# A vision network on eight cores: stores of two chunks at once, and attention weights made one stage earlier

## The chip, the cores and the metric

The kernel runs on one Trainium2 chip, as one program on 8 NeuronCores. Each core works on its own part of a batch of four images and no core waits for another. The metric is device microseconds (us) of the slowest core. The profile shown is of one execution, on the slowest core of that execution (core 4).

## The reference

The network has several layers; the change is in the first one, a windowed attention on feature maps of 192 channels and 56x56 points. What matters here of it:

```python
xn = batchnorm(x)                          # statistics over all four images
qkv = einsum('bchw,oc->bohw', xn, qkv_w) + qkv_b     # 576 channels: q, k, v
# attention logits of every point: a 7x7 convolution of [q, k] of a head
# with dm_w (49 outputs, 64 inputs, 7x7) plus dm_b and rel_bias
attn = softmax(conv7x7(qk, dm_w) + dm_b + rel_bias)  # 49 neighbours
out = sum over the 49 neighbours of attn * v
```

After it come a projection and an MLP, a gating layer, a second attention, a state-space scan and an output layer. They fill the rest of the time and are not touched.

## The kernel before, in words

`network` calls the stages one after the other. Each stage allocates its buffers and semaphores and ends with a barrier of all engines (L117); the next starts from nothing but what lies in DRAM. The first two stages are the ones that matter.

**Stage A, `batchnorm_qkv`.** SP loads the four images in six pieces (`a_seen`), VectorE (DVE) takes their statistics (L281), and from these come a scale `a_sc` and a shift `a_sh` per channel (L306 to L313). DVE folds the scale into the weights (`a_wf`, L315 and L316); ScalarE (ACT) rounds them (L251) and DVE forms the rest (L325), so that a product in full precision is three products of rounded halves (`product`, L94). TensorE (PE) multiplies the raw weights `a_wt` by the shift: twelve small products (L355 to L360) that give the bias. The images of this core (`a_x`) are cut into 7 chunks of 8 rows. For each chunk ACT rounds the input (`round_x`, L247), DVE forms the rest (`cut_x`, L329), and PE makes 9 result groups of 448 columns (numbered n = 9 s + j for chunk s, group j) in 8 PSUM banks. Groups of even n are copied out by ACT (L265), of odd n by DVE (L344), into one of three buffers `a_out` of one chunk each, whose rows are 62 points wide (56 and a margin of zeros). From there the chunk goes to the DRAM tensor `qkvp`: 12 stores per chunk (L199), six issued by SP and six by ACT, of 248 or 124 KB, each as soon as its group is copied out. In DRAM a store writes, for each of its 128 or 64 channels, one contiguous run of 8 rows x 62 points x 4 bytes = 1984 bytes. GpSimd (POOL) writes the margins above and below from `a_zero` (L233, six DMAs), in runs of 3 rows, 744 bytes. At the end SP and ACT wait until all their stores have landed.

**Stage B, `window_attention`.** It runs over 12 heads. For a head, SP loads q and k (`b_qk`, four DMAs, L575). DVE makes the inputs of the convolution from them, in a form that needs fewer products: `fourths`, `ones`, `steps`, `twos`, `zeros`, `ends` write `b_cut` (L1056 to L1106). ACT rounds them (`b_cuth`, L847) and POOL forms the rest (`b_cutl`, L629). The weights must go through the same form once: SP and ACT load the 7x7 weights in 14 DMAs (`b_band<-in_dm_wT`, L565), DVE combines the taps (`unit_weights`, `double_weights`, `other_weights`, L1006 to L1044, 26 instructions on 128x392) into 13 weights, ACT rounds each (L839) and POOL forms the rest of each (L624); both parts stay in `b_wdm`. On DVE the three groups of weight instructions stand between the input instructions of head 0, on ACT and POOL between their rounding of inputs.

PE runs the convolution of a head as seven groups a = 0 to 6 of 4 or 8 slots (L94, `b_pc<-b_cuth,b_wdm`). Group 0 waits for the first four weights and the first inputs, group 2 for eight weights and the second inputs, group 4 for the third inputs. DVE and ACT join the groups into logits (L1118 to L1156). The first group of the next head waits until DVE's `first` (L1151) has read the last groups. The order of every engine is written out by a loop over slots; no planner chooses it.

Of the kernel before, what the change touches and what calls it, by code (L numbers as in the profile page):

```python
# [119 lines left out]
def batchnorm_qkv(nc, x_all, x, gamma, beta, qkv_wT, qkv_b, ident, qkvp):  # L120

    with ExitStack() as ctx:
# [6 lines left out]
        seen = [sb(f"a_seen{i}", [128, N]) for i in range(RING)]  # L129
        wt = sb("a_wt", [128, 3, 3 * C])  # L130
# [17 lines left out]
        out = [sb(f"a_out{i}", [128, 9, 8, PW]) for i in range(OB)]  # L148
# [23 lines left out]
        first_stored = [sem(f"a_first_stored{i}") for i in range(OB)]  # L172
        second_stored = [sem(f"a_second_stored{i}") for i in range(OB)]
# [12 lines left out]
        def store(eng, n, i, stored):  # L186
            s, j = divmod(n, 9)
            q, c = divmod(s, NCH)
            b = 2 * q + i
            rows = slice(3 + 8 * c, 11 + 8 * c)  # L190
            half = lo if i == 0 else hi
            pieces = {i: ((0, 0, 128, slice(0, 128)),), 2 + i: ((0, 128, 64, lo), (1, 0, 64, hi)), 4 + i: ((1, 64, 128, slice(0, 128)),),
                      6 + i: ((2, 0, 128, slice(0, 128)),), 8: ((2, 128, 64, half),)}
            for t, c0, channels, p in pieces.get(j, ()):
                if n % 2:
                    eng.wait_ge(odd_out, odds(n + 1))
                else:
                    eng.wait_ge(even_out, evens(n + 1))
                eng.dma_start(qkvp[t, b * C + c0:b * C + c0 + channels, rows, :].rearrange("p h w -> p (h w)"),  # L199
                              out[s % OB][p, j, :, :].rearrange("p h w -> p (h w)")).then_inc(stored[s % OB], 16)  # L200

        @block.sync
        def _(sp):
# [7 lines left out]
            for n in range(9 * STEPS):  # L211
                store(sp, n, 0, first_stored)
            for o in range(OB):
                sp.wait_ge(first_stored[o], 16 * 6 * len(range(o, STEPS, OB)))

        @block.gpsimd
        def _(p):
# [8 lines left out]
            for i in range(OB):  # L226
                p.memset(out[i][:, :, :, :], 0.0).then_inc(zero_set, 1)
            p.wait_ge(x_loaded[NCH - 1], 16)
            p.wait_ge(zero_set, 1)
            for t in range(3):  # L230
                for r in (0, PW - 3):
                    dst = qkvp[t].rearrange("(n p) h w -> p n (h w)", p=128)[:, :, r * PW:(r + 3) * PW]
                    p.dma_start(dst, zero[:, :, :]).then_inc(border_stored, 16)  # L233
            p.wait_ge(border_stored, 16 * 6)

        @block.scalar
        def _(a):
            a.dma_start(swap[:, lo], ident[:, hi]).then_inc(swap_loaded, 16)
            a.dma_start(swap[:, hi], ident[:, lo]).then_inc(swap_loaded, 16)
            a.wait_ge(merged, 9)  # L240
            a.activation(std[:, :], var[:, :], ACT.Sqrt, bias=EPS).then_inc(std_done, 1)

# [9 lines left out]
            round_x(0)  # L252
            a.wait_ge(bias_step, 3)
            a.wait_ge(zero_set, 1 + OB)
            for s in range(STEPS):
                if s + 1 < STEPS:
                    round_x(s + 1)
                if s >= OB:
                    a.wait_ge(first_stored[s % OB], 16 * 6 * (s // OB))
                    a.wait_ge(second_stored[s % OB], 16 * 6 * (s // OB))  # L260
                for j in range(9):
                    n = 9 * s + j
                    if n % 2 == 0:
# [12 lines left out]
        def _(v):
            for n in range(3 * STAT_PAIRS):
# [39 lines left out]
            v.wait_ge(bias_summed, 1)  # L317
            v.tensor_tensor(bias[:, :], ps[1][:, 0:5], qb[:, :], ALU.add).then_inc(bias_step, 1)
# [3 lines left out]
            v.wait_ge(folded, 6)  # L322
# [4 lines left out]
            def cut_x(s):  # L327
                v.wait_ge(x_rounded, s + 1)
                v.tensor_tensor(rounded(x_lo[s % 2][:, :, :]), xs[:, :, s * CH:(s + 1) * CH], x_hi[s % 2][:, :, :], ALU.subtract).then_inc(x_cut, 1)  # L329

            cut_x(0)
            v.wait_ge(bias_step, 3)
            v.wait_ge(zero_set, 1 + OB)
            for s in range(STEPS):
                if s + 1 < STEPS:
                    cut_x(s + 1)
                if s >= OB:
                    v.wait_ge(first_stored[s % OB], 16 * 6 * (s // OB))
                    v.wait_ge(second_stored[s % OB], 16 * 6 * (s // OB))
                for j in range(9):  # L340
                    n = 9 * s + j
                    if n % 2:
                        v.wait_ge(projected, n + 1)
                        v.tensor_scalar(out[s % OB][:, j, :, 3:3 + W], ps[n % 8][:, 0:CH].rearrange("p (h w) -> p h w", w=W),  # L344
                                        bias[:, j // 2:j // 2 + 1], None, ALU.add).then_inc(odd_out, 1)

        @block.tensor
        def _(pe):
# [3 lines left out]
            pe.wait_ge(par_loaded, 16 * 6)  # L352
            pe.wait_ge(scaled, 4)
            for j in range(4):
                pe.matmul(ps[1][:, j:j + 1], wt[:, 0, 128 * j:128 * j + 128], sh[:, 0:1], start=True, stop=False)  # L355
                pe.matmul(ps[1][:, j:j + 1], wt[lo, 1, 128 * j:128 * j + 128], sh[lo, 1:2], start=False, stop=True)
            pe.matmul(ps[1][lo, 4:5], wt[:, 0, 512:576], sh[:, 0:1], start=True, stop=False)
            pe.matmul(ps[1][lo, 4:5], wt[lo, 1, 512:576], sh[lo, 1:2], start=False, stop=True)
            pe.matmul(ps[1][hi, 4:5], wt[:, 2, 512:576], sh[:, 2:3], start=True, stop=False)
            pe.matmul(ps[1][hi, 4:5], wt[hi, 1, 512:576], sh[hi, 1:2], start=False, stop=True).then_inc(bias_summed, 1)  # L360
            pe.wait_ge(w_cut, 3)
            pe.wait_ge(bias_step, 1)
# [9 lines left out]
            for s in range(STEPS):  # L372
# [22 lines left out]
def window_attention(nc, qkvp, dm_wT, dm_b, rel_bias, sel, onehot, ident, att):  # L395

    with ExitStack() as ctx:
# [3 lines left out]
        wdm_hi, wdm_lo = (sb(f"b_wdm{i}", [128, 13, 4, M2]) for i in range(2))  # L401
# [49 lines left out]
        weights_rounded = sem("b_weights_rounded")  # L451
        weights_cut = sem("b_weights_cut")
# [51 lines left out]
        flat = spare[:, :, :, :, :, :, :].rearrange("p d c t r a i -> p (d c t r a i)")  # L504
        raw = flat[:, 0:28 * M2].rearrange("p (k a b) -> p k a b", k=7, a=4)
        tap = lambda k: raw[:, k, :, :].rearrange("p a b -> p (a b)")
        whole = values_turned[:, :, :].rearrange("p j c -> p (j c)")

        def put(k):

            if k in (6, 12):
                return tap(3 if k == 6 else 6)
            i = WEIGHT_ORDER.index(k)
            return whole[:, 4 * M2 * i:4 * M2 * i + 4 * M2] if i < 9 else flat[:, 4 * M2 * (i + 4):4 * M2 * (i + 5)]

# [3 lines left out]

        def flat_weight(t, k):  # L520
            return t[:, k, :, :].rearrange("p a b -> p (a b)")
# [41 lines left out]
        def load_taps(eng, s, r, p0, d0, n, loaded):  # L563
            for i in range(n):
                eng.dma_start(raw[64 * s:64 * s + 64, :, p0 + i, TAPS * r:TAPS * r + TAPS], dm_wT[:, d0 + 2 * i, :, :]).then_inc(loaded, 16)  # L565

        @block.sync
        def _(sp):
# [22 lines left out]
            with nc.allow_non_contiguous_dma(reason="rows of one parity; weights, once"):  # L591
                load_head(0)
                sp.wait_ge(cleared, 3)
                load_taps(sp, 0, 0, 0, 0, 4, raw_first)
                load_taps(sp, 1, 0, 0, 1, 3, raw_first)
# [19 lines left out]
        def _(p):  # L615
            p.memset(flat[:, 14 * M2:28 * M2], 0.0).then_inc(cleared, 1)
# [3 lines left out]
            def cut_weights(i0, i1):  # L620
                for i in range(i0, i1):
                    k = WEIGHT_ORDER[i]
                    p.wait_ge(weights_rounded, i + 1)
                    p.tensor_tensor(rounded(flat_weight(wdm_lo, k)), put(k), flat_weight(wdm_hi, k), ALU.subtract).then_inc(weights_cut, 1)  # L624
# [7 lines left out]
            cut_weights(0, 4)  # L632
            cut_weights(4, 8)
            cut_inputs(1)
            cut_weights(8, 13)
# [3709 lines left out]
```

## Time and profile before

| what | value |
|---|---|
| median of the runs | 2214.27 us (two runs: 2209.26 and 2219.28) |
| the profiled execution | 2212.33 us, of which the span from first to last instruction is 2210.5 us |
| spans of the eight cores | 2190.1 to 2210.5 us |
| busy share of the span: PE, DVE, ACT, POOL | 80%, 68%, 44%, 25% |

The span is read as a sequence of stages: stage A takes the first 152 us, stage B goes on from there. Shares over the whole span say little about either; each is read from its own windows. Lines (L199) are those of the kernel before.

### The profile page before, as it was taken

The page shows a single profiled execution, that of the slowest core. Times are in us where ns is not written, and L with a number is a line of the kernel's source. Part 1 is how long each engine was busy: PE and PEld are TensorE (multiplying, and loading weights), DVE is VectorE, ACT ScalarE, POOL GpSimd, SP SyncE. Part 2 cuts the span into 40 slices and gives each one's busy share as a digit, 9 for nine tenths or more (in the row PEclk, how much of TensorE's full clock was granted, in tenths as well). Part 3 has the DMA queues.
Part 4 walks back from the last instruction along what each step waited for, and adds up shares of the span by engine and source line. Part 5 has one row for each costly group of instructions (what it writes and reads, how often), then busy time and mean ns, then how long its engine had stood idle before and what let it go on. Part 6 is the DMA issues. An engine that isn't in the chain of part 4 may idle for free. (4 is left out here: it accounts for less than half of the span.)

```text
span 2210.5 us, 33742 instructions; the slowest of 8 cores (2190.1 to 2210.5 us)
## 1 busy us (share of the span) xinstructions
PE 1764.3 (80%) x13605; PEld 1089.7 (49%) x13605; DVE 1502.5 (68%) x1930; ACT 974.1 (44%) x1617; POOL 557.2 (25%) x411
## 2 busy tenths in 40 slices
PE   1944799999999985999787676778877995778885
PEld 1523688777777764666433553333333431333231
DVE  5429878887887853566443786742886565999783
ACT  1312266666666663232221353125541445776662
POOL 3007244454444400000302221330000002333440
PEclk9976788999999998899878898889989897798688
DMA  8992121112122002341214441320001124000003
GB/s 283 187 164 54 18 58 26 27 27 62 29 36 53 9 9 72 103 126 46 86 63 146 132 154 44 136 75 0 0 13 41 72 79 105 1 1 1 15 1 100
DMA packets 134620, 146.68 MB, mean 66 GB/s; under 512 B 77440, under 2 KB 127212, under 8 KB 133696
## 3 DMA queue, kind: packets, MB, share of 16 engines
q1 hardware_dynamic: 117136, 112.69, 19.0%
q0 software_dynamic: 6160, 19.99, 3.2%
q10 hardware_dynamic: 11168, 11.84, 2.8%
q8 instruction: 108, 1.77, 0.3%
q14 instruction: 48, 0.39, 0.1%
HBM read 89.78 MB, written 54.69 MB: 65 GB/s over the span
## 5 line engine op out<-in xcount | busy, mean ns | idle before, releaser
L94 PE MATMUL b_pc<-b_cuth,b_wdm 128*98 128x392 f32 x1248 | 417.7, 374 | 76.0 <-POOL b_wdm L624 47.4
L629 POOL TENSOR_TENSOR b_cutl<-b_cut,b_cuth 128x868 fp32r<-128x868 f32 x72 | 255.4, 3568 | 339.6 <-ACT b_cuth L847 339.6
L94 PEld LDWEIGHTS b_pc<-b_cuth,b_wdm 128*98 128x98 f32 x1248 | 217.1, 174 | 104.3 <-POOL b_wdm L624 59.8
L94 PE MATMUL b_pc<-b_cutl,b_wdm 128*98 128x392 f32 x624 | 222.1, 356 | 0.0
L902 ACT ACTIVATE b_band<-b_psel 124x392 f32<-124x392 f32 x320 | 141.6, 497 | 72.9 <-PE b_psel L753 69.0
L3959 DVE TENSOR_TENSOR_SCAN s_h<-s_da,s_h,s_pb 128x448 f32<-128x448 f32 (+1 forms) x126 | 134.5, 1109 | 0.5
L3998 POOL TENSOR_TENSOR s_dt<-s_dt,s_dtu 128x448 f32<-128x448 f32 x50 | 56.6, 1133 | 307.6 <-ACT s_dtu L3865 239.3
L875 ACT ACTIVATE b_at<-b_pbt 128x448 bf16<-128x448 bf16 x162 | 79.4, 547 | 77.2 <-PE b_pbt L730 77.2
L753 PE MATMUL b_psel<-b_at,b_sel 128*124 128x196 bf16 x704 | 100.3, 259 | 15.2 <-ACT b_band L902 12.5
L94 PEld LDWEIGHTS b_pc<-b_cutl,b_wdm 128*98 128x98 f32 x624 | 109.8, 176 | 5.1
L3759 PE MATMUL s_pd<-s_dtt,s_wd 48*128 48x448 f32 x100 | 83.6, 925 | 34.4 <-DVE s_dt L3979 17.6
L3941 DVE TENSOR_TENSOR s_pb<-s_dtu,s_pb 128x896 f32<-128x896 f32 (+1 forms) x75 | 79.8, 1064 | 34.6 <-PE s_pb L3779 34.2
L1648 ACT ACTIVATE c_hid<-c_ph,c_vec 128x448 f32<-128x448 f32 x84 | 50.0, 632 | 119.3 <-PE c_ph L94 119.2
L3143 DVE SCALAR_TENSOR_TENSOR j_zc<-j_zt,kept_vec,j_zc 128x896 f32<-128x896 f32 x88 | 91.0, 1102 | 8.5 <-ACT j_zt L3084 8.5
L753 PEld LDWEIGHTS b_psel<-b_at,b_sel 128*124 128x124 bf16 x704 | 76.0, 139 | 40.5 <-ACT b_band L902 28.0
L770 PE MATMUL b_po<-b_band,b_vt 124*32 124x112 f32 x2464 | 94.7, 278 | 0.8 <-issue 0.8
L3877 ACT ACTIVATE s_da<-s_dt,s_vec 128x448 f32<-128x448 f32 (+1 forms) x150 | 89.7, 646 | 4.1 <-POOL s_dt L3998 3.4
L94 PE MATMUL c_ph<-c_xah,c_w 128*128 128x448 f32 (+1 forms) x336 | 83.5, 394 | 4.1 <-DVE c_xal L1659 4.1
L847 ACT ACTIVATE b_cuth<-b_cut 128x868 fp32r<-128x868 f32 x72 | 63.8, 939 | 52.1 <-DVE b_cut L1069 32.3
L770 PEld LDWEIGHTS b_po<-b_band,b_vt 124*32 124x32 f32 x2464 | 71.3, 113 | 25.1 <-issue 24.5
L2662 PE MATMUL e_pc<-e_at,e_diag 128*128 128x448 f32 x144 | 56.5, 555 | 23.8 <-ACT e_at L2690 23.8
L94 PE MATMUL a_ps<-a_xhi,a_wf 128*128 128x448 f32 (+1 forms) x224 | 63.2, 419 | 4.1 <-DVE a_xlo L329 4.1
(717 smaller groups left out, 4193.5 us busy)
## 6 DMA issues: line engine op xcount, KB each, us to landing
b_qk<-mid_qkvp SPq DMA_DIRECT2D x48, 240.2 KB
a_seen<-in_x_all SPq DMA_DIRECT2D x6, 1568.0 KB, 14.9
d_vt<-mid_vd SPq DMA_DIRECT2D x60, 96.0 KB
mid_qkvp<-a_out SPq DMA_DIRECT2D x21, 248.0 KB, 10.3
mid_qkvp<-a_out ACTq DMA_DIRECT2D x21, 248.0 KB, 10.0
a_x<-in_x SPq DMA_DIRECT2D x7, 672.0 KB, 16.4
c_ain<-mid_att SPq DMA_DIRECT2D x7, 672.0 KB
c_xin<-in_x SPq DMA_DIRECT2D x7, 672.0 KB
```

Source lines behind the costliest of these rows:

```text
L94: mm = pe.matmul(dst, rounded(w[a]), rounded(x[b]), start=start and i == 0, stop=stop and i == 2)
L629: p.tensor_tensor(rounded(cut_lo[n % 2][:, c0:c1]), cut[n % 2][:, c0:c1], cut_hi[n % 2][:, c0:c1], ALU.subtract).then_inc(inputs_cut, 1)
L753: mm = pe.matmul(selection(h, x)[0:124, sl, (c - c0) * 196:(c - c0) * 196 + 196], selt[:, sl, c, :], at[:, dp, c, 28 * hf:28 * hf + 28, :] ...
L770: mm = pe.matmul(pO[32 * g:32 * g + 32, 112 * s:112 * s + 112], vt[:, 14 * hf + 4 * s + g + d, 32 * (h % 4):32 * (h % 4) + 32], band_part( ...
L847: a.activation(rounded(cut_hi[n % 2][:, c0:c1]), cut[n % 2][:, c0:c1], ACT.Copy).then_inc(inputs_rounded, 1)
L875: last = a.activation(at[:, dp, :, 8 * q:8 * q + 8, :], bank[:, 448 * dp:448 * dp + 448].rearrange("p (n c i) -> p c n i", c=CL, i=NI), AC ...
L902: a.activation(band_part(h, hf, 2 * dp + sl)[:, c0:c0 + 2, :, :, :, :].rearrange("p c t r a i -> p (c t r a i)"), selection(h, x)[0:124, s ...
L3143: v.scalar_tensor_tensor(dst, src, gw[:, t, k:k + 1], dst, ALU.mult, ALU.add).then_inc(tap_done, 1)
L3759: pe.matmul(img(pD[:, 0, 0:CH]), wd[:, k, 128 * u:128 * u + 128], src, start=True, stop=True).then_inc(step_done, 1)
L3877: last = a.activation(da[j % 4][:, e, 0:n], dt[g % RING][:, 0:n], ACT.Exp, scale=al[:, at:at + 1])
L3941: v.tensor_tensor(b, dtu[g % RING][:, 0:n].rearrange("p (o n) -> p o n", o=1).broadcast_to([128, 2, n]), b, ALU.mult).then_inc(b_used, 1)
L3959: v.tensor_tensor_scan(along(h[j % 4][:, e, 0:n]), along(da[j % 4][:, e, 0:n]), along(pB[j % 2][:, e, 0:n]), state, ALU.mult, ALU.add).the ...
```

## The change

Three things are done.

First, in stage A an output buffer holds two chunks (16 rows), there are two of them instead of three, and stores wait for the second chunk of a pair: a store then writes runs of 16 x 62 x 4 = 3968 bytes. The seventh chunk is stored alone. There are 48 stores of results instead of 84, with the same bytes. The second buffer lies over `a_seen`, so its margin is cleared only after the statistics; only the margins are cleared now. The wait for a free buffer is split in thirds of the nine groups.

Second, the weights of the convolution are made in stage A. They arrive in one DMA, already laid out (`taps_laid`, `in_dm_taps`), issued by POOL after the bias products. DVE combines them between its copies of chunks 3, 4, 5 and after the last copy of chunk 6, in parts of `a_x` that are used up; ACT rounds them ahead of the last group of chunks 4 and 5 and after its last stores, POOL forms the rest. Stage B loses the 14 DMAs, the clearing of `b_band`, the 26 DVE instructions, 13 of ACT and 13 of POOL, and the waits for them.

Third, the twelve bias products go behind the first two pairs of result groups of chunk 0; ACT rounds the first chunk before the statistics are done, and DVE forms its rest ahead of that of the weights.

```diff
-        STAT_PAIRS, OB, RING = SAMPLES // 2, 3, 3
+        STAT_PAIRS, OB, RING = SAMPLES // 2, 2, 3
...
-        out = [sb(f"a_out{i}", [128, 9, 8, PW]) for i in range(OB)]
+        out = [sb("a_out", [128, 9, 16, PW])[:, :, :, :], area[:, 0:LAID].rearrange("p (j h w) -> p j h w", j=9, h=16)]
...
+        closes = lambda s: s % 2 == 1 or s == STEPS - 1
+        place = lambda s, j: out[s // 2 % OB][:, j, 8 * (s % 2):8 * (s % 2) + 8, 3:3 + W]
...
-                eng.dma_start(qkvp[t, b * C + c0:b * C + c0 + channels, rows, :].rearrange("p h w -> p (h w)"),
-                              out[s % OB][p, j, :, :].rearrange("p h w -> p (h w)")).then_inc(stored[s % OB], 16)
+                eng.dma_start(qkvp[t, i * C + c0:i * C + c0 + channels, first:first + rows, :].rearrange("p h w -> p (h w)"),
+                              out[g % OB][p, j, 0:rows, :].rearrange("p h w -> p (h w)")).then_inc(stored[g % OB][j // 3], 16)
...
+            p.wait_ge(bias_summed, 1)
+            p.dma_start(area[:, LAID:LAID + 28 * M2], taps).then_inc(raw_loaded, 16)
+            for i, k in enumerate(MADE):
+                p.wait_ge(weights_rounded, i + 1)
+                p.tensor_tensor(rounded(flat_weight(wdm_lo, k)), put(k), flat_weight(wdm_hi, k), ALU.subtract).then_inc(weights_cut, 1)
...
+            round_x(0)
+            a.wait_ge(merged, 9)
+            a.activation(std[:, :], var[:, :], ACT.Sqrt, bias=EPS).then_inc(std_done, 1)
...
+                    if j == 8 and 4 <= s < 6:
+                        round_weights(4 * (s - 4), 4 * (s - 3))
+                    if s % 2 == 0 and s // 2 >= OB and j % 3 == 0:
+                        a.wait_ge(first_stored[s // 2 % OB][j // 3], 16 * IN_THIRD[0][j // 3] * (s // 2 // OB))
+                        a.wait_ge(second_stored[s // 2 % OB][j // 3], 16 * IN_THIRD[1][j // 3] * (s // 2 // OB))
...
+            store(a, STEPS - 1, 8, 1, second_stored)
+            round_weights(8, 13)
...
+                    if (s, j) == (3, 2):
+                        unit_sums()
+                    if (s, j) == (3, 7):
+                        unit_weights()
+                    if (s, j) == (4, 5):
+                        double_sums()
+                    if (s, j) == (5, 2):
+                        double_weights()
...
+            other_weights()
...
+                    if s == 0 and j == 2:
+                        biases()
+                    if s == 0 and j == 3:
+                        pe.wait_ge(bias_step, 1)
...
             fourths(0)
             ones(0)
-            unit_weights()
             steps(0)
-            double_weights()
             twos(0)
-            other_weights()
...
+def taps_laid(w):
+
+    import numpy as np
+    laid = np.zeros((2, 64, 7, 4, 2, TAPS), w.dtype)
+    for half, r, at, n, first in ((0, 0, 0, 4, 0), (1, 0, 0, 3, 1), (1, 1, 0, 4, 0), (0, 1, 1, 3, 1)):
+        laid[half, :, :, at:at + n, r] = w[:, first::2].transpose(0, 2, 1, 3)
+    return laid.reshape(128, 28 * M2)
```

`unit_sums`, `unit_weights`, `double_sums`, `double_weights` and `other_weights` are the 26 instructions of before on the same 128x392 tiles, with waits until PE has finished the chunks whose input they overwrite.

What PE finds in its row at the start of chunk 0. Before, the bias products (`a_ps<-a_sh,a_wt`) stand ahead of the first products of chunk 0 (`a_xhi,a_wf`):

```order
L357 MATMUL a_ps<-a_sh,a_wt 64x1
L358 MATMUL a_ps<-a_sh,a_wt 64x1
L359 MATMUL a_ps<-a_sh,a_wt 64x1
L360 MATMUL a_ps<-a_sh,a_wt 64x1
L94 MATMUL a_ps<-a_xhi,a_wf 128x448
L94 MATMUL a_ps<-a_xlo,a_wf 128x448
```

Now, on PE, at the end of the second pair of groups (n = 2 and 3) of chunk 0; `a_wt` lies inside `a_seen` here, so it shows under that name:

```order
L94 MATMUL a_ps<-a_xhi,a_wf 128x448 x2
L94 MATMUL a_ps<-a_xlo,a_wf 128x448
L94 MATMUL a_ps<-a_xhi,a_wf 128x448
L468 MATMUL a_ps<-a_sh,a_seen 128x1
L469 MATMUL a_ps<-a_sh,a_seen 128x1
```

The twelve bias products moved from ahead of the first product to behind the 24th.

What SP finds in its row from the loads of stage A on, before:

```order
L210 DMA a_x<-in_x 128x3x448 x7
L199 DMA mid_qkvp<-a_out 128x496
L199 DMA mid_qkvp<-a_out 64x496 x2
L199 DMA mid_qkvp<-a_out 128x496 x2
L199 DMA mid_qkvp<-a_out 64x496
```

And now, on SP, at the same place:

```order
L238 DMA a_x<-in_x 128x3x448 x7
L212 DMA mid_qkvp<-a_out 128x992
L212 DMA mid_qkvp<-a_out 64x992 x2
L212 DMA mid_qkvp<-a_out 128x992 x2
L212 DMA mid_qkvp<-a_out 64x992
```

The first six stores now carry chunks 0 and 1 together and come when chunk 1 is copied out; four such groups follow instead of seven.

What DVE finds in its row at the start of stage B, from the last input of `ones(0)` to the start of `steps(0)`, before:

```order
L1071 TENSOR_TENSOR b_cut<-b_dq 128x434
L1072 TENSOR_TENSOR b_cut<-b_dq 128x434
L1006 TENSOR_TENSOR b_band<-b_band 128x392
L1007 TENSOR_TENSOR b_band<-b_band 128x392
L1008 TENSOR_TENSOR b_band<-b_band 128x392
L1009 TENSOR_SCALAR b_band<-b_band 128x392
L1011 TENSOR_SCALAR b_band<-b_band 128x392
L1012 TENSOR_SCALAR b_band<-b_band 128x392
L1014 SCALAR_TENSOR_TENSOR b_vt<-b_band 128x392
L1015 SCALAR_TENSOR_TENSOR b_vt<-b_band 128x392
L1016 SCALAR_TENSOR_TENSOR b_vt<-b_band 128x392
L1017 SCALAR_TENSOR_TENSOR b_vt<-b_band 128x392
```

And now, on DVE, from the same inputs on through `steps(0)` to `twos(0)`:

```order
L1084 TENSOR_TENSOR b_cut<-b_dq 128x434
L1085 TENSOR_TENSOR b_cut<-b_dq 128x434
L1096 TENSOR_TENSOR b_dq<-b_qk 128x960
L1096 TENSOR_TENSOR b_dq<-b_qk 128x900
L1104 SCALAR_TENSOR_TENSOR b_dp<-b_dq 128x16x56
```

The weight instructions are gone from between the inputs of head 0; `steps(0)` follows `ones(0)` at once.

## Rows read from the trace of the kernel before

**Rows 1.** Stage A by windows: length, busy time (instructions) by engine, clock, DMA, GB/s.

```profile
core 4: us, PE busy (x) PEld busy (x) DVE busy (x) ACT busy (x) POOL busy (x), PEclk, DMA share, GB/s
58.00:62.00 4.00, 4.00 (x13) 2.69 (x13) 0.99 (x2) 0.64 (x1) 0.00 (x0) 1.00 1.04 124
70.00:136.00 66.00, 66.00 (x340) 39.07 (x336) 25.57 (x32) 23.63 (x32) 0.00 (x0) 1.00 1.07 197
136.00:146.00 10.00, 0.31 (x2) 0.00 (x0) 0.00 (x0) 0.64 (x1) 0.00 (x0) 0.77 1.01 190
146.00:152.00 6.00, 0.00 (x0) 0.00 (x0) 0.00 (x0) 0.00 (x0) 0.04 (x1) 0.50 0.15 37
```

**Rows 2.** Stage B, SP and DVE in order of time.

```profile
151.95 3.62 SPq L575 DMA_DIRECT2D b_qk<-mid_qkvp  x4
182.84 56.88 SPq L575 DMA_DIRECT2D b_qk<-mid_qkvp  x8
...
163.57 2.16 DVE L1056 SCALAR_TENSOR_TENSOR b_dp<-b_qk 128x960 f32<-128x960 f32 x2 [10.04 <-DMA b_qk<-mid_qkvp]
...
207.94 3.62 DVE L1056 SCALAR_TENSOR_TENSOR b_dp<-b_qk 128x960 f32<-128x960 f32 x2
...
217.28 0.56 DVE L1126 TENSOR_TENSOR b_p<-b_two,b_pc 98x392 f32<-98x392 f32 x1 [0.25 <-PE b_pc L94]
...
227.57 0.57 DVE L1143 SCALAR_TENSOR_TENSOR b_one<-b_p,b_one 98x392 f32<-98x392 f32 x1 [3.83 <-ACT b_m L918]
...
241.23 0.87 DVE L1151 TENSOR_TENSOR b_lg<-b_pc,b_one 98x392 f32<-98x392 f32 x1
```

**Rows 3.** Stage B, PE in order of time: where it had waited.

```profile
183.68 0.65 PE L94 MATMUL b_pc<-b_cuth,b_wdm 128*98 128x392 f32 x1 [47.38 <-POOL b_wdm L624]
...
205.09 0.62 PE L94 MATMUL b_pc<-b_cuth,b_wdm 128*98 128x392 f32 x1 [10.06 <-ACT b_one L860]
...
222.34 0.62 PE L94 MATMUL b_pc<-b_cuth,b_wdm 128*98 128x392 f32 x1 [5.16 <-issue]
...
242.25 0.62 PE L94 MATMUL b_pc<-b_cuth,b_wdm 128*98 128x392 f32 x1 [6.52 <-DVE b_lg L1151]
```

**Rows 4.** Start of chunk 0, all engines in order of time.

```profile
47.78 0.56 PE L355 MATMUL a_ps<-a_sh,a_wt 128*128 128x1 f32 x2 [2.65 <-DVE a_sh L313]
...
48.90 0.41 DVE L316 TENSOR_SCALAR a_wf<-a_wt,a_sc 128x384 f32<-128x384 f32 x1
...
52.76 0.37 PE L360 MATMUL a_ps<-a_sh,a_wt 64*64 64x1 f32 x2
...
53.50 2.08 DVE L325 TENSOR_TENSOR a_wf<-a_wf 128x576 fp32r<-128x576 f32 x3
...
55.50 3.01 DVE L329 TENSOR_TENSOR a_xlo<-a_x,a_xhi 128x1344 fp32r<-128x1344 f32 x2
...
57.19 0.71 PE L94 MATMUL a_ps<-a_xhi,a_wf 128*128 128x448 f32 x1 [4.06 <-DVE a_xlo L329]
```

**Rows 5.** Stores in order of time, SP, ACT, DVE: start, length, idle before.

```profile
60.77 76.71 SPq L199 DMA_DIRECT2D mid_qkvp<-a_out  x42
...
136.36 1.15 ACTq L199 DMA_DIRECT2D mid_qkvp<-a_out  x2
...
74.08 1.27 DVE L344 TENSOR_SCALAR a_out<-a_ps,a_bias 128x448 f32<-128x448 f32 x2
```

**Rows 6.** DMA view of 58 to 62 us: the queue that had packets.

```profile
q0 software_dynamic: 131, 0.50, 103.7%
```

**Rows 7.** DVE's weight instructions in stage B (those that touch `b_band`).

```profile
163.50:204.30 40.80, 0.00 (x0) 0.00 (x0) 20.83 (x26) 1.60 (x4) 0.22 (x1) 0.63 0.43 80
```

**Rows 8.** POOL: the first inputs' rest, and nine weights' rest with min/median/max ns.

```profile
170.29 5.66 POOL L629 TENSOR_TENSOR b_cutl<-b_cut,b_cuth 128x868 fp32r<-128x868 f32 x2 [13.64 <-ACT b_cuth L847]
...
L624 POOL TENSOR_TENSOR b_wdm<-b_vt,b_wdm x9: 1187/1353/1944, 177.4 to 202.9; 128x392 fp32r<-128x392 f32 x9
```

**Rows 9.** Head 1's load of q and k, by windows.

```profile
184.00:191.00 7.00, 7.00 (x27) 6.19 (x27) 6.93 (x12) 2.02 (x4) 3.80 (x3) 0.62 0.84 142
191.00:193.00 2.00, 2.00 (x13) 1.83 (x12) 2.00 (x2) 0.00 (x0) 2.00 (x2) 1.00 0.00 0
```

More of the change, by code:

```diff
@@ L171, in batchnorm_qkv @@
         odd_out = sem("a_odd_out")
[L172 to L173 removed]
+        first_stored = [[sem(f"a_first_stored{i}{third}") for third in range(3)] for i in range(OB)]
+        second_stored = [[sem(f"a_second_stored{i}{third}") for third in range(3)] for i in range(OB)]
+        IN_THIRD = ((3, 1, 2), (1, 3, 2))
+        raw_loaded = sem("a_raw_loaded")
+        weight_step = sem("a_weight_step")
+        weight_ready = sem("a_weight_ready")
+        weights_rounded = sem("a_weights_rounded")
+        weights_cut = sem("a_weights_cut")
+        MADE = (7, 8, 0, 1, 9, 10, 2, 3, 4, 5, 11, 6, 12)
+        raw = area[:, LAID:LAID + 28 * M2].rearrange("p (k a b) -> p k a b", k=7, a=4)
         block = ctx.enter_context(nc.Block())
@@ L184, in odds, with store @@
             return n // 2
[L186 to L190, printed above, removed]
+        NG = (NCH + 1) // 2
+        closes = lambda s: s % 2 == 1 or s == STEPS - 1
+        place = lambda s, j: out[s // 2 % OB][:, j, 8 * (s % 2):8 * (s % 2) + 8, 3:3 + W]
+        def store(eng, s, j, i, stored):
+            g = s // 2
+            first, rows = 3 + 16 * g, 8 * (s % 2 + 1)
             half = lo if i == 0 else hi
@@ L210, in _ @@
                 sp.dma_start(xs[:, :, c * CH:(c + 1) * CH], xv[0, :, :, c * CH:(c + 1) * CH]).then_inc(x_loaded[c], 16)
-            for n in range(9 * STEPS):
-                store(sp, n, 0, first_stored)
+            for s in range(STEPS):
+                for j in range(9):
+                    if closes(s):
+                        store(sp, s, j, 0, first_stored)
             for o in range(OB):
-                sp.wait_ge(first_stored[o], 16 * 6 * len(range(o, STEPS, OB)))
+                for third in range(3):
+                    sp.wait_ge(first_stored[o][third], 16 * IN_THIRD[0][third] * len(range(o, NG, OB)))
         @block.gpsimd
@@ L226, in _ @@
             for i in range(OB):
-                p.memset(out[i][:, :, :, :], 0.0).then_inc(zero_set, 1)
+                if i == OB - 1:
+                    p.wait_ge(seen_done, 3 * STAT_PAIRS)
+                for x in (0, PW - 3):
+                    last = p.memset(out[i][:, :, :, x:x + 3], 0.0)
+                last.then_inc(zero_set, 1)
             p.wait_ge(x_loaded[NCH - 1], 16)
@@ L251, in _, with round_weights @@
                 a.activation(rounded(wf_hi[:, t, :]), wf[:, t, :], ACT.Copy).then_inc(w_rounded, 1)
-            round_x(0)
+            def round_weights(i0, i1):
+                for i in range(i0, i1):
+                    k = MADE[i]
+                    a.wait_ge(weight_ready, i + 1)
+                    a.activation(rounded(flat_weight(wdm_hi, k)), put(k), ACT.Copy).then_inc(weights_rounded, 1)
             a.wait_ge(bias_step, 3)
@@ L316, in _ @@
                 v.tensor_scalar(wf[:, t, C:], wt[:, t, C:], sc[:, t:t + 1], None, ALU.mult).then_inc(folded, 1)
+            cut_x(0)
+            for t in range(3):
+                v.wait_ge(w_rounded, t + 1)
+                v.tensor_tensor(rounded(wf_lo[:, t, :]), wf[:, t, :], wf_hi[:, t, :], ALU.subtract).then_inc(w_cut, 1)
             v.wait_ge(bias_summed, 1)
-            v.tensor_tensor(bias[:, :], ps[1][:, 0:5], qb[:, :], ALU.add).then_inc(bias_step, 1)
+            v.tensor_tensor(bias[:, :], ps[7][:, 0:5], qb[:, :], ALU.add).then_inc(bias_step, 1)
             v.wait_ge(bias_step, 1)
@@ L829, in _ @@
         def _(a):
-            a.wait_ge(cleared, 3)
-            with nc.allow_non_contiguous_dma(reason="weights, once"):
-                load_taps(a, 1, 1, 0, 0, 4, raw_second)
-                load_taps(a, 0, 1, 1, 1, 3, raw_second)
-            def round_weights(i0, i1):
-                for i in range(i0, i1):
-                    k = WEIGHT_ORDER[i]
-                    a.wait_ge(weight_ready, i + 1)
-                    a.activation(rounded(flat_weight(wdm_hi, k)), put(k), ACT.Copy).then_inc(weights_rounded, 1)
             def round_inputs(n):
```

236 lines of the change are left out of this document (102 added, 134 removed).

## The prediction

> **What bounds the kernel now.** Shares over the whole span mix some ten stages, so I read the two stages that the change touches, first by windows, then each engine in order of time. In stage A two things are full at once [rows 1]: PE is busy 66.0 of 66 us from 70 to 136 us, and the DMA engines stand at 1.07 of their time while they move 197 GB/s. PE ends first: from 136 to 146 us no engine computes and the stores still run at 190 GB/s. Then the queues drain, and stage B issues its first load at 151.95 us [rows 2]. So the end of stage A is set by the stores, some 10 us behind PE.
>
> In stage B, DVE sets the pace of head 0. It starts at 163.57 us, when q and k have landed, and from there to `first` at 241.23 us it idles only 0.25 + 3.83 us [rows 2]. PE waits meanwhile: for the weights' rest, then three more times for hand-offs from ACT, POOL and DVE [rows 3]. The next head's convolution starts 1.0 us after `first`, at 242.25 us. Whatever brings that moment forward brings the end of the kernel forward, since the later heads follow in a fixed order.
>
> **The bias products.** Before, PE's first product waits for DVE's rest of the input until 57.19 us, with the bias products behind it [rows 4]. Now DVE goes from the folds (48.90 + 0.41 = 49.3 us) to one rest of the input (half of 3.01) and the rest of the weights (2.08): 52.9 us, and PE can start at 53.0, 4.2 us earlier. But the twelve bias products, 5.35 us from 47.78 to 53.13, ran in time in which PE was waiting; now they stand in the stream of a PE that is full. Bounds: 4.2 us gained if they cost nothing, 1.2 lost if they cost what their row shows. I take that row: PE's train is 1.2 us later. ACT's early rounding of the first chunk lies ahead of its wait for the statistics, where it was idle.
>
> **The stores.** They carry 16.0 MB (7 chunks of 6 x 248 + 6 x 124 KB, 2.286 MB each). At 197 GB/s that is 81.2 us, ended at 146, so they were in effect running from 64.8 us, 4.0 after the first issue at 60.77 [rows 5]; in between the margin's stores had the queues [rows 1, 6]. Now the first store waits for the first copy of chunk 1, 74.08 + 0.64 = 74.7 us, with PE's delay 75.9, and the bytes flow 0 to 4 us later, say 2: 77.9 us. The stores thus begin 13 us later, into queues that were already full, and the question is how much faster 3968-byte runs go.
>
> The trace has two lengths of run under a full load: 744 bytes at 124 GB/s and 1984 bytes at 197 [rows 1]. Per run that is 6.0 and 10.1 ns of the core's DMA time, so 3.28 ns for each further 1000 bytes and some 3.6 ns fixed. By that line 3968 bytes take 16.6 ns: 239 GB/s. The ends are 197 (no gain) and the case that stores are no longer the limit at all. I take 239, an estimate from the two rows.
>
> Then, with 4.57 MB (19.1 us) for a pair and a chunk every 11 us: first pair 77.9 to 97.0; second from 99.9 to 119.0; third from 121.9 to 141.0; the seventh chunk, in old runs at 197, 11.6 us, to 152.6. That is **6.6 us later** than 146 (13.1 later at 197 throughout). The buffers come free in time: chunk 4 is first copied at about 107 us and chunk 6 at about 129, after 97 and 119.
>
> The trace makes the rate depend on the length of a run far beyond what the Trainium skill states (DMA: Bandwidth & Descriptors, "Why small descriptors are slow (HBM only)"): a fixed overhead of about 3 bus cycles a packet against one cycle per 32 bytes. By that, 744 and 1984 bytes would differ by some 8%, where the rows differ by 59%, and doubling 1984 bytes would give about 2%; its result is the first rival below.
>
> **The weights in stage A.** From 70 to 136 us DVE is idle 40 of 66 us, ACT 42 and POOL all of it [rows 1]; 20 of the 26 DVE instructions (15 us or so at the row's mean, 20.83 / 26 = 0.8 us [rows 7]) and the rounding go into these gaps. They stand ahead of copies on DVE and ACT, and PE waits for copies; but eight banks let a copy be some 8 us late, and no burst is longer than six instructions, 5 us. So I cost them at nothing; without that cover it would be 15 us of a full PE. The last six DVE instructions and five roundings follow the last copy at 136.36 + 1.2, and POOL's five rests, 1.19 to 1.94 us each [rows 8], end between 146.5 and 150. That is ahead of the stores at 152.6. It is a floor too: stage A cannot end more than about 3 us earlier than now, however fast the stores are. The weights' single load should run before 77.9 us, between the margins and the results.
>
> **Stage B.** Without the 14 loads beside them, q and k of head 0 should land as those of head 1 do: issued from 182.84, all in by 191 us [rows 2, 9], where head 0 took 11.6 us until DVE started. I take 8.8: **2.8 us earlier** (2 to 3.4).
>
> DVE's way to `first` was 77.7 us, of which 20.83 were weight instructions [rows 7] and 4.1 idle: 52.8 us of other work. What is late next? PE's group 0 needs only the inputs' rest, 175.95 [rows 8] instead of 183.68. From 183.68 to 242.25 PE worked about 37 us beside its waits, and 12.4 + 37 = 49 us after DVE's start, so DVE's 52.8 still ends last. DVE may idle up to 4 us as before; and it gets some time back where POOL no longer cuts weights beside it (the same two instructions took 2.16 us at 163.57 and 3.62 at 207.94 [rows 2]). I take 53.7: **24 us gained** (20.8 to 27).
>
> **The sum.** +6.6 - 2.8 - 24 = -20.2 us, from 2212.3 us (the profiled execution) to 2192.1. The median of the runs lies 1.9 above that execution, so 2194.
>
> **Rivals.** *The stores get no faster.* For it: the DMA share of 1.07 says that the engines are full, and a full engine may move bytes, not runs. Against: the 744-byte rows. Stage A ends 13.1 us later, the sum is -13.7, 2200.5. The Trainium skill's rule above (DMA: Bandwidth & Descriptors, "Why small descriptors are slow (HBM only)") would have it so, within its 2%.
>
> *The stores cease to be the limit.* If long runs also relieve the memory, the weights' last step sets the end of stage A, 3 us earlier than now: -29.8, 2184.5.
>
> *Head 0 gains only what its first group gains.* If PE and its hand-offs, not DVE, are the next limit, as the three short waits in [rows 3] could mean, the gain there is 183.68 - 175.95 = 7.7: +6.6 - 2.8 - 7.7 = -3.9, 2210.
>
> *The long runs are slower.* The margin's packets held 0.50 MB / 131 = 3.8 KB each [rows 6] and had the lowest rate, 124 GB/s; if that came from the size of what an engine moves at one time and not from the 744-byte runs, a pair takes 36.9 us and stage A's stores end at 77.9 + 3 x 36.9 + 11.6 = 200.2, 54 us later: +27.4, **2242**, slower than before. It decides from the point where the stores end 26.8 us later, 16.0 MB in 94.9 us: below 169 GB/s.
>
> **How the numbers follow.** The forecast has 0.48, no faster stores 0.28, no limit by stores 0.12, the small gain 0.07, the slower runs 0.05. The range reaches from the fast end (-3 - 3.4 - 27 = -33) nearly to the small gain: 2182 to 2208. A change of 2% is 44 us, about what a measurement of this kernel can tell from none; no case but a mixture of mishaps reaches it: 0.02 faster, 0.96 within, 0.02 slower.
>
> **What would show it.** In the profile after: 3968-byte stores at 230 to 250 GB/s in 80 to 140 us; PE full from its start at 53 us to 138; stage B's first load at about 158 us; DVE there without weights, `first` some 54 us after its start; head 1 at about 221 us. It is wrong if PE stalls in chunks 4 to 6 for a buffer or a copy, if the rate of long runs lies near 197 or above 280, or if head 0 waits for something that hid behind the weights.

## The result, and the profile after

The changed kernel takes 2190.29 us (median of 11 runs) against 2218.99 (10 runs of the kernel before), 28.7 us less; the ratio is **0.986, 95% interval 0.9834 to 0.9886**, some 31 us. The ratio leaves out executions in which the cores of a die run at a lower granted clock (one of 2298.6 us here, 0.79 to 0.81 on cores 0 to 3 beside 0.89 to 0.90 on the others), the medians do not. Forecast were 2194 us, and 2192.1 for the profiled execution, which took 2188.1.

The slowest core of a profile is another one in each run, so the stages are compared by medians over the eight cores. "Last copy" is the start of ACT's last copy of a result group, "first load" SP's first load of stage B, "start" DVE's first instruction there, `first` the operation of that name in head 0, all in us:

| kernel | last copy | first load | load to start | start to `first` | `first` | ratio to before |
|---|---|---|---|---|---|---|
| before | 136.1 | 152.0 | 11.1 | 77.6 | 240.5 | 1 |
| changed | 137.2 | 152.0 | 8.7 | 54.6 | 215.5 | 0.986 |

So 25.0 us are won by `first`: none at the end of stage A, 2.4 in the load, 23 in head 0. Stage A of the changed kernel by windows (its slowest core, core 1):

```profile
core 1: us, PE busy (x) PEld busy (x) DVE busy (x) ACT busy (x) POOL busy (x), PEclk, DMA share, GB/s
80.00:92.00 12.00, 12.00 (x64) 7.01 (x62) 4.90 (x6) 4.24 (x6) 0.00 (x0) 1.00 1.02 273
92.00:104.00 12.00, 12.00 (x63) 7.19 (x63) 6.68 (x11) 4.56 (x7) 0.00 (x0) 1.00 0.47 154
104.00:116.00 12.00, 12.00 (x62) 6.71 (x60) 8.78 (x16) 5.72 (x10) 0.79 (x1) 1.00 0.99 264
116.00:128.00 12.00, 12.00 (x63) 6.99 (x59) 7.55 (x12) 6.41 (x11) 4.31 (x6) 1.00 0.50 153
128.00:140.00 12.00, 10.45 (x55) 6.03 (x53) 5.41 (x11) 3.58 (x7) 2.87 (x3) 1.00 1.04 248
```

Where [rows 1] had 197 GB/s at a share of 1.07 throughout, a pair now runs at 264 to 273 (259 in the mean of the cores, 80 to 92 us) and leaves the queues half idle until the next pair. PE is still full. What the faster pairs gain, their later start and the late last chunk take back. The end of the stage, us by us, first before (core 4), then changed (core 1):

```profile
146.00:147.00 1.00, 0.00 (x0) 0.00 (x0) 0.00 (x0) 0.00 (x0) 0.00 (x0) 0.50 0.49 103
148.00:149.00 1.00, 0.00 (x0) 0.00 (x0) 0.00 (x0) 0.00 (x0) 0.00 (x0) 0.50 0.13 38
150.00:151.00 1.00, 0.00 (x0) 0.00 (x0) 0.00 (x0) 0.00 (x0) 0.00 (x0) 0.50 0.02 6
```

```profile
146.00:147.00 1.00, 0.00 (x0) 0.00 (x0) 0.00 (x0) 0.00 (x0) 0.00 (x0) 0.50 1.11 266
148.00:149.00 1.00, 0.00 (x0) 0.00 (x0) 0.00 (x0) 0.00 (x0) 0.00 (x0) 0.50 0.58 189
149.00:150.00 1.00, 0.00 (x0) 0.00 (x0) 0.00 (x0) 0.00 (x0) 0.00 (x0) 0.50 0.06 22
```

Before, the stores did not end at 146: on core 4 they ran on, at a DMA share down to 0.13, to 150. ACT's last store of each, with the us from issue to landing (issued at 137.0 before, at 139.2 in the changed kernel, whose second buffer shows as `a_seen`):

```profile
mid_qkvp<-a_out ACTq DMA_DIRECT2D x1, 124.0 KB, 13.9
...
mid_qkvp<-a_seen ACTq DMA_DIRECT2D x1, 124.0 KB, 10.9
```

In the median of the cores the last store landed at 150.9 us before and lands at 150.8 now: the end of stage A has not moved.

Stage B of the changed kernel, SP and DVE in order of time (core 1), which answers to [rows 2]:

```profile
151.34 3.95 SPq L666 DMA_DIRECT2D b_qk<-mid_qkvp  x4
...
160.14 2.16 DVE L1069 SCALAR_TENSOR_TENSOR b_dp<-b_qk 128x960 f32<-128x960 f32 x2 [8.64 <-DMA b_qk<-mid_qkvp]
...
166.95 5.75 DVE L1096 TENSOR_TENSOR b_dq<-b_qk 128x960 f32<-128x960 f32 x2
...
178.69 4.04 DVE L1182 TENSOR_SCALAR b_mapb<-b_rel,b_dmb 128x6 f32<-128x6 f32 x2
...
186.35 5.71 DVE L1069 SCALAR_TENSOR_TENSOR b_dp<-b_qk 128x960 f32<-128x960 f32 x2
...
200.45 0.56 DVE L1139 TENSOR_TENSOR b_p<-b_two,b_pc 98x392 f32<-98x392 f32 x1 [2.96 <-PE b_pc L94]
...
218.43 0.87 DVE L1164 TENSOR_TENSOR b_lg<-b_pc,b_one 98x392 f32<-98x392 f32 x1
```

Here `first` comes 58.3 us after the start; so it does on core 5, while the other six cores take 54.3 to 54.6. Core 4, for one (DVE, and POOL's second and third inputs' rests):

```profile
179.69 2.11 DVE L1182 TENSOR_SCALAR b_mapb<-b_rel,b_dmb 128x6 f32<-128x6 f32 x2
...
185.44 5.62 DVE L1069 SCALAR_TENSOR_TENSOR b_dp<-b_qk 128x960 f32<-128x960 f32 x2
...
215.70 0.88 DVE L1164 TENSOR_TENSOR b_lg<-b_pc,b_one 98x392 f32<-98x392 f32 x1
...
178.52 14.52 POOL L711 TENSOR_TENSOR b_cutl<-b_cut,b_cuth 128x868 fp32r<-128x868 f32 x4 [5.80 <-ACT b_cuth L913]
```

Steps (L1096) and the next head's fourths (L1069) take 5.6 to 5.8 us, and the bias map (L1182) 2.1 to 4.0, while POOL forms rests beside them (fourths took 2.16 us at 160.14, with POOL idle). On cores 1 and 5 the bias map took 2 us more than elsewhere. So DVE's `b_m` (L1132), which comes after it and for which PE waits, was 2 us later; and PE, idle for 5.07 us until then, went on at a granted clock of 0.50 (core 1, PE in order of time, then a window), so that DVE then waited 2.96 us for PE at 200.45:

```profile
193.06 0.65 PE L94 MATMUL b_pc<-b_cuth,b_wdm 128*98 128x392 f32 x1 [5.07 <-DVE b_m L1132]
```

```profile
193.00:199.00 6.00, 5.94 (x18) 5.25 (x19) 4.49 (x7) 0.00 (x0) 0.00 (x0) 0.50 0.00 0
```

### The profile page after: what moved, and what is told of

Same layout as the page of the kernel before. It is cut to its first block and busy times, and to the rows that moved or that the text cites. A ratio compares the mean times of both kernels' runs of the same rounds, so it can differ in the third digit from the quotient of the medians.

```text
span 2186.3 us, 33727 instructions; the slowest of 8 cores (2163.5 to 2186.3 us)
## 1 busy us (share of the span) xinstructions
PE 1770.4 (81%) x13605; PEld 1082.4 (50%) x13605; DVE 1490.2 (68%) x1929; ACT 976.0 (45%) x1618; POOL 531.4 (24%) x412
## 5 line engine op out<-in xcount | busy, mean ns | idle before, releaser
L94 PE MATMUL b_pc<-b_cuth,b_wdm 128*98 128x392 f32 x1248 | 407.3, 365 | 56.2 <-POOL b_cutl L711 33.3
L94 PEld LDWEIGHTS b_pc<-b_cuth,b_wdm 128*98 128x98 f32 x1248 | 208.4, 167 | 85.4 <-POOL b_cutl L711 35.8
L94 PE MATMUL b_pc<-b_cutl,b_wdm 128*98 128x392 f32 x624 | 216.6, 347 | 0.0
L94 PEld LDWEIGHTS b_pc<-b_cutl,b_wdm 128*98 128x98 f32 x624 | 105.3, 169 | 5.4
```

Source lines behind the costliest of these rows:

```text
L94: mm = pe.matmul(dst, rounded(w[a]), rounded(x[b]), start=start and i == 0, stop=stop and i == 2)
```

## The experiments

My theory: the length of a run sets the rate of a full store queue, what is left in the queues when PE ends sets the end of stage A, and in head 0 DVE sets the pace, stretched by POOL. Rivals: a price per store, or the mere later start, makes the rate; stage A is bound by its bytes whatever the order; hand-offs set head 0. Medians over the cores, as above:

| kernel | last copy | first load | load to start | start to `first` | `first` | ratio to before (95%) |
|---|---|---|---|---|---|---|
| stores and bias products alone | 137.6 | 153.7 | 12.0 | 77.6 | 243.4 | none |
| weights alone | 131.7 | 157.0 | 8.5 | 54.6 | 220.4 | 0.993 (0.9908 to 0.9951) |
| short runs | 138.1 | 167.3 | 8.7 | 54.6 | 231.2 | 0.9952 (0.9928 to 0.9976) |
| more stores | 139.6 | 155.5 | 9.1 | 55.1 | 220.1 | 0.9888 (0.9866 to 0.9909) |
| bias products in front | 132.6 | 149.1 | 9.0 | 56.6 | 214.3 | 0.9864 (0.9816 to 0.9911) |
| last three chunks alone | 137.4 | 157.4 | 9.0 | 54.6 | 221.4 | 0.9904 (0.9876 to 0.9931) |
| first chunk alone, bias in front | 133.0 | 145.7 | 8.9 | 55.1 | 209.8 | 0.9844 (0.982 to 0.9869) |
| head 0's rests on DVE | 137.3 | 153.4 | 9.0 | 50.3 | 212.7 | 0.9868 (0.9846 to 0.9891) |
| the last two together | 133.0 | 146.7 | 8.7 | 50.3 | 205.4 | 0.9815 (0.9795 to 0.9836) |

Kernels with the same stage A (changed, rests on DVE) have first loads of 152.0 and 153.4: differences of 1.5 us there are scatter.

**Stores and bias products alone.** Stage A of the changed kernel without the lines of the weights, stage B as before.

```diff
-            p.dma_start(area[:, LAID:LAID + 28 * M2], taps).then_inc(raw_loaded, 16)
...
-                        round_weights(4 * (s - 4), 4 * (s - 3))
...
-                        unit_sums()
...
-            other_weights()
```

> The first and the third part of the change alone: stage A of the changed kernel without the making of the weights, stage B of the kernel before, which makes them there. Theory 1, the stores and the bias products are worth nothing by themselves and the gain is all in stage B: first load at 152 us (before 152.0, changed 152.0, medians of the cores), from DVE's start to the operation first 77.6 us as before, ratio to before 1.000. Theory 2, the weights' work in stage A takes back a gain of the stores: without it stage A ends 2 to 4 us earlier, first load at 148 to 150, ratio 0.998.

Measured: 153.7, 77.6, `first` 243.4. Only two of its runs can be compared, too few for a ratio: 2213.7 and 2215.9 us, beside 2217.7 to 2223.1 of before. By `first` theory 1 holds: without the weights' move nothing is won there (2.9 us are lost, little more than the scatter), though the two runs are some us shorter. The weights' work costs stage A nothing: the last copy is at 137.6 without it and 137.2 with it.

**Weights alone.** Every chunk stored alone (groups of one), bias products in front.

```diff
+        GROUPS = ((0,), (1,), (2,), (3,), (4,), (5,), (6,))
...
-        closes = lambda s: s % 2 == 1 or s == STEPS - 1
+        closes = lambda s: s == of(s)[-1]
```

> The second part of the change alone: the weights made in stage A, but every chunk stored alone, as soon as it is copied, and the bias products in front (the new buffers, and DVE's and ACT's new order at the start, stay). Theory 1, the pairs paid for the weights' load: the queues carry 1.4 MB more than before at the 196 GB/s of short runs, 7 us, so stage B's first load comes at 157 to 159 us instead of 152.0, head 0 gains as in the changed kernel (8.8 + 54.6 us behind that load), first at 220 to 222 instead of 215.5, ratio to before 0.990. Theory 2, the pairs did nothing: the short runs have the same end as the changed kernel, 152 us, and the ratio is 0.986.

Measured: 157.0 and 220.4, as theory 1 has it. The queues are full again, at 199 GB/s in the mean of the cores from 80 to 140 us; on core 6:

```profile
140.00:146.00 6.00, 0.00 (x0) 0.00 (x0) 0.00 (x0) 0.00 (x0) 1.77 (x2) 0.50 1.10 196
146.00:152.00 6.00, 0.00 (x0) 0.00 (x0) 0.00 (x0) 0.00 (x0) 0.00 (x0) 0.50 0.80 161
```

The first load is 5.0 us later than in the changed kernel, but the two differ in the bias products too. The kernel that differs by the pairs alone is the one with the bias products in front (below), with a first load at 149.1: beside the weights' load of 1.4 MB the pairs are worth 7.9 us. They pay for that load. The ratio, 0.993, is less of a gain than the 0.990 expected.

**Short runs.** Each store of a pair as two stores of 8 rows, issued at the same moment.

```diff
+                for r in range(0, rows, 8):
-                eng.dma_start(qkvp[t, i * C + c0:i * C + c0 + channels, first:first + rows, :].rearrange("p h w -> p (h w)"),
+                    eng.dma_start(qkvp[t, i * C + c0:i * C + c0 + channels, first + r:first + r + 8, :].rearrange("p h w -> p (h w)"),
```

> The changed kernel, but each store of a pair is issued as two stores of 8 rows, at the same moment: runs of 1984 bytes instead of 3968, the same buffers and the same start. Theory 1, the length of a run sets the rate of a full queue: a pair takes 4.57 MB / 197 GB/s = 23.2 us instead of some 17 to 19, the stores end near 158 us, and stage B's first load (median of the cores) moves from 152.0 to about 160 us; the kernel is some 8 us slower than the changed one, ratio to before near 0.990. Theory 2, a fixed price per store sets it: the same, since there are twice as many stores. Theory 3, the stores are only faster because they start when the margins are gone: 1984-byte runs reach 250 GB/s too in 80 to 92 us, and the first load stays at 152.

Measured: full queues to the end, at 183 GB/s in the mean of the cores (80 to 140 us); core 3, its slowest:

```profile
80.00:92.00 12.00, 12.00 (x63) 6.82 (x61) 5.04 (x7) 4.43 (x6) 0.00 (x0) 1.00 1.09 178
...
152.00:158.00 6.00, 0.00 (x0) 0.00 (x0) 0.00 (x0) 0.00 (x0) 0.00 (x0) 0.50 1.08 176
```

The first load is at 167.3, 15 us late where theory 1 asked for 8. The later start alone (theory 3) is out. That these runs are slower than the 199 GB/s of the same length in the kernel with weights alone is not explained.

**More stores.** Each store of a pair as two stores of half the channels, so as many stores, in long runs.

```diff
+                half_of = channels // 2 if rows == 16 else channels
+                for r in range(0, channels, half_of):
```

> The changed kernel, but each store of a pair is issued as two stores of half the channels, 16 rows each: as many stores as before the change, runs of 3968 bytes as after it. Theory 1 (the length of a run): as the changed kernel, 260 to 270 GB/s in 80 to 92 us and the first load at 152 us. Theory 2 (a price per store): near 197 GB/s and about 160 us, as with the short runs. Theory 3 (only the later start): 152 us.

Measured: 260 GB/s from 80 to 92 us in the mean of the cores (changed: 259); core 0, its slowest:

```profile
80.00:92.00 12.00, 12.00 (x63) 7.48 (x62) 4.83 (x7) 3.14 (x4) 0.00 (x0) 1.00 0.99 250
```

So the rate hangs on the length of the run and not on the number of stores: theory 2 is out. The first load is still 3.5 us late. ACT issues the extra stores in its own order, two in 2.32 us, and its copies stand behind them (last copy 2.3 us later); I read the delay from that, and did not test it.

**Bias products in front.**

```diff
+            biases()
...
-                    if s == 0 and j == 2:
-                        biases()
```

> The changed kernel with the twelve bias products ahead of the first result group again, where PE waits for DVE. Theory 1, the products stand in a full PE stream and drop its clock: in the changed kernel they take 3.6 us there and the granted clock falls to 0.5 behind them in 63 to 66 us, worth another 2.5 to 3 us; in front, PE starts at about 53.2 us, the clock does not fall, PE and the stores end some 6 us earlier and stage B's first load comes at 146 us instead of 152. Theory 2, the products cost only their 3.6 us and the clock falls anyway: 148.5 us. Theory 3, the stores alone set the end of the stage, by their rate over the whole stage: at most 1 us gained, 151.

In the changed kernel the products stand in PE's stream, and the clock falls behind them (core 1, PE in order of time, then windows):

```profile
60.30 0.28 PE L468 MATMUL a_ps<-a_sh,a_seen 128*128 128x1 f32 x2
...
63.88 0.74 PE L94 MATMUL a_ps<-a_xhi,a_wf 128*128 128x448 f32 x1
```

```profile
60.00:64.00 4.00, 4.00 (x28) 3.78 (x26) 0.01 (x1) 0.00 (x0) 0.00 (x0) 0.83 1.09 128
64.00:66.00 2.00, 2.00 (x7) 1.37 (x9) 0.47 (x4) 1.57 (x2) 0.57 (x1) 0.50 1.02 85
66.00:70.00 4.00, 4.00 (x18) 2.56 (x14) 3.22 (x4) 1.46 (x3) 0.00 (x0) 0.57 1.08 129
```

With the products in front (core 3, the same windows) it does not:

```profile
60.00:64.00 4.00, 4.00 (x23) 2.64 (x25) 0.92 (x3) 1.29 (x2) 0.00 (x0) 1.00 1.07 81
64.00:66.00 2.00, 2.00 (x10) 0.63 (x7) 0.54 (x1) 0.33 (x1) 0.00 (x0) 1.00 0.98 74
66.00:70.00 4.00, 4.00 (x24) 2.64 (x23) 2.45 (x3) 2.17 (x3) 0.00 (x0) 1.00 1.12 129
```

From 63 to 66 us all eight cores are at 1.00 here and in the three other kernels with the products in front, and at 0.5 to 0.78 in the changed kernel. From its first product of chunk 0 to its last of chunk 6 PE takes 76.9 us here (mean of the cores; 76.9 before, too) and 82.7 in the changed kernel: 5.8 us more, of which the products themselves are some 3.6. So the clock part of theory 1 is shown. PE began 1.3 us later here, and the last copy comes 4.6 us earlier, between theories 1 and 2 in size. Of this only 3 us reach the first load: the last pair and the last chunk in short runs still stand in the queues. The ratio tells no difference from the changed kernel, and `first` is only 1.2 us earlier: head 0 took 2 us longer in the median of the cores.

**Last three chunks alone.**

```diff
+        GROUPS = ((0, 1), (2, 3), (4,), (5,), (6,))
```

> The changed kernel, but only the first four chunks are stored in pairs; chunks 4, 5 and 6 are stored alone, each as soon as it is copied out. Theory 1, the end of the stage is what is left in the queues when PE ends (a pair that could only begin at 121 us, and the last chunk behind it): alone, chunk 4 begins at 109 and each chunk takes 11.6 us at 197 GB/s, beside 11 us of PE, so the stores end near 144 us, the weights' last rest (145.2 us) sets the end, and stage B's first load comes at 147.5 instead of 152.0. Theory 2, the lower rate of short runs takes back what the earlier start gives: 151 to 153.

My theory failed here, 157.4 instead of 147.5, and theory 2, right in direction, was too small by 4 us. The short runs went at 175 to 193 GB/s on its slowest core (core 3), less than the 208 that PE makes (2.286 MB in 11 us):

```profile
116.00:128.00 12.00, 12.00 (x64) 6.72 (x62) 8.02 (x12) 6.70 (x12) 3.98 (x4) 1.00 1.07 193
128.00:140.00 12.00, 11.90 (x62) 6.69 (x60) 4.59 (x8) 4.14 (x9) 3.99 (x4) 1.00 1.08 175
```

An earlier start in short runs is worse than a later one in long runs. So the next kernel turned it round.

**First chunk alone, bias products in front.** The odd chunk is stored first, and chunks 5 and 6 are the last pair.

```diff
-        closes = lambda s: s % 2 == 1 or s == STEPS - 1
+        pair_of = lambda s: (s + 1) // 2
+        closes = lambda s: s % 2 == 0
```

> The changed kernel with the bias products in front and the first chunk stored alone instead of the last, so that chunks 5 and 6 are the last pair. Theory 1, what stands in the queues when PE ends sets the end of the stage: with the bias products in front alone this was a pair and a chunk in short runs, 149.05 us (last copy at 132.6); now a pair, whose 4.57 MB may start at 123.5 and take 18 us: stores to 141.5, first load at 144. Theory 2, the stage is bound by all its bytes at the rates of the queues, and the single chunk at the start, among the margins and the weights' load, takes what the end gains: 148 to 150.

Measured: 145.7, 3.4 us before the bias products in front alone (144 expected): theory 1 in direction and nearly in size.

**Head 0's rests on DVE.**

```diff
-            cut_inputs(0)
-            cut_inputs(1)
-            for n in range(2, 3 * NH):
+            for n in range(3, 3 * NH):
...
+            rests(0)
```

> The changed kernel, but the six rests of head 0's inputs are formed by DVE instead of POOL (behind steps, behind the bias map, behind the next head's ones). Theory 1, POOL's rests stretch DVE's instructions beside them: in the changed kernel steps took 5.7 us, the next head's fourths 5.6 to 5.7, the bias map 2.1 to 4.0, where 2.16 and 0.4 are their times alone, 9 us in all; without POOL these return to 2.2, 2.2 and 0.4, the six rests cost DVE some 6 us, and from DVE's start to first it is 51.5 us instead of 54.6. Theory 2, DVE's own rests wait for ACT's rounding and PE's hand-offs set the pace: 54 to 58, no gain.

Measured, DVE on core 4:

```profile
167.95 2.17 DVE L1095 TENSOR_TENSOR b_dq<-b_qk 128x960 f32<-128x960 f32 x2
170.03 2.03 DVE L1173 TENSOR_TENSOR b_cutl<-b_cut,b_cuth 128x868 fp32r<-128x868 f32 x2
...
177.89 0.34 DVE L1187 TENSOR_SCALAR b_mapb<-b_rel,b_dmb 128x6 f32<-128x6 f32 x2
...
183.83 2.17 DVE L1068 SCALAR_TENSOR_TENSOR b_dp<-b_qk 128x960 f32<-128x960 f32 x2
```

The stretched instructions are back at 2.17, 0.34 and 2.17 us, the six rests cost DVE 6.1, and `first` comes 50.2 to 51.1 us after the start on all eight cores, cores 1 and 5 included. Theory 1 holds, with 4.3 us gained for 3.1 expected. The Trainium skill (SBUF — State Buffer, "SBUF: two separate sides") says that DVE with two inputs in SBUF and a GpSimd operation that reads there take turns at one shared pair of ports, whole instructions at a time; the trace agrees for steps, whose inputs are two, 5.74 us beside POOL and 2.17 without (core 4). The ratio, 0.9868, does not tell this kernel from the changed one.

**The last two together.** Both edits above.

> Bias products in front, first chunk stored alone, and head 0's rests on DVE, all in the changed kernel. If the three add up: first load at 144 us, DVE's start 8.9 later, first 51.5 after that, 204.5 instead of 215.5 us; 11 us less than the changed kernel, 2179 us, ratio to before 0.981. If stage A is bound by its bytes and head 0 by hand-offs: as with the bias products in front alone, 149 + 9 + 54.6 = 212.6, ratio 0.985.

Measured: `first` at 205.4 (204.5 expected), 2180.06 us in the median, 0.9815. By `first` it is 10 us ahead of the changed kernel. By the ratio it is ahead too, but the two intervals (0.9795 to 0.9836, and 0.9834 to 0.9886) still touch.

## Why the prediction was right, and where it was not

The time came out 4 us below the forecast, inside the range, and the forecast's case was the one that happened: in six of the eight cores `first` was set by DVE, and the pairs' rate by the length of their runs. That the time was so near is partly luck. Forecast was a change of 20.2 us, from a median of 2214.27; measured were 25.0 at `first`, and the kernel before had a median of 2218.99 beside the changed one. One term of the sum was wrong.

**The stores: the step that failed.** "6.6 us later than 146" came out as 0.0 (first load, medians; 0.6 earlier between the two slowest cores). Two errors add up. I took 146 us as the end of the stores before, though [rows 1] show 37 GB/s after it: the last one landed at 150.9, so the forecast end, 152.6, was only 1.7 us later, not 6.6. And the line through two rates gave 239 GB/s where 259 was measured (264 to 273 on core 1): at 259 a pair takes 17.6 us instead of 19.1, which ends the stores at 151.1, and 150.8 was measured. The line also took its 744-byte row from another queue [rows 6]; how much of that row's rate comes from the length of its runs stays open. The shape of the forecast was right: pairs with a pause between them, and a late last chunk.

**No faster stores**, the first rival, is out: 259 against 194 GB/s (before, mean of the cores from 80 to 92 us), 33% for twice the length. The 2% that I drew from the Trainium skill (DMA: Bandwidth & Descriptors, "Why small descriptors are slow (HBM only)") does not hold for these stores; the measurement decides. That "batching" transfers from 2 to 4 KB can raise the rate much, as the Trainium skill has it (Perfetto Trace Analysis, "DMA Optimizations"), agrees.

**The other rivals** are out as well. The stores are still the limit: the last one lands 1.2 us before the first load, and that is no earlier than before. Long runs are not slower, 259 GB/s against the 124 of that case. Head 0 gained 23 us and not 7.7.

**The bias products.** 1.2 us later was forecast, 1.1 measured at the last copy, but that is luck in the parts. PE began 4.5 us earlier (mean of the cores; 4.2 forecast), and its stream was 5.8 us longer (5.35 forecast): the products took 3.6 of them (60.30 to 63.88 on core 1), and the fallen clock, which the forecast did not have, the rest. The bound of 4.2 us gained, products in front and PE early, was nearly reached by the kernel that did it: 3.5 us before the old last copy.

**The weights in stage A** cost nothing, as forecast. The floor that I gave them was wrong: POOL's last rest of them ended at 144.1 (median), not between 146.5 and 150, and with the first chunk alone and the bias products in front the first load comes 6.3 us earlier than before, not 3 at most.

**The load of q and k**: 2.8 us forecast, 2.4 measured.

**Head 0**: 24 us forecast, 23 measured (77.6 to 54.6); on the two cores with the late bias map 19.3. That DVE "gets some time back" with POOL's weight rests gone was wrong: the next head's fourths took 5.6 us instead of 3.62 [rows 2], since POOL's rests of the inputs now fall upon it. DVE's own work was mis-sized by about 1 us.

**What stays open.** The gain is 25.0 us by `first`, 24.2 between the profiled executions, 25 to 37 by the interval of the ratio: whether a few us more come later in the kernel can't be told, since from `first` to the end the cores of one execution differ by some 16 to 19 us.

## What to carry to other kernels

A queue has ended where its share is zero, not where its rate breaks: a stage that waits for the last byte is priced from there. A move is worth what the stage's last wait lets through: the pairs and the moved bias products won nothing at `first` by themselves, and the pairs paid for the weights' load when that came. Look for who runs beside a moved instruction, as well as for whom it waits.

## What the runs showed of the hardware

- Twelve products of one column in the middle of a full PE stream were followed, on all eight cores of each of the six kernels that have them there, by a stretch at a granted clock of 0.5 instead of 1.00 (1.2 and 2.4 GHz); in the four kernels of the experiments with the same products ahead of the stream the clock stayed at 1.00 on all cores from 52 to 80 us.
- Stores in runs of 1984 bytes went at 183 GB/s when two neighbouring halves were issued together, at 183 to 189 in the last three chunks alone, and at 196 (before) and 199 (weights alone) when every chunk was stored alone, in the mean of the cores. Why, these runs don't tell.
- The two instructions of the bias map, 128x6 each, took 0.34 us together alone and 2.1 to 4.0 beside POOL's rests.
